# Silu written with tanh, and SBUF laid out anew for the first loads of two stages

## What was changed

Silu of a chunk was one ScalarE activation. Now ScalarE computes t = tanh(u/2) and VectorE forms (t + 1) * u, which is twice silu(u); the copy of the transformed chunk scales by 0.0625 instead of 0.125 to make up for it. The next chunk's matmuls into `pU` wait for VectorE's step (`vSi`).

The SBUF tensors of all three stages are declared in another order, which sets what lies over what. The single function that waited for a whole stage is split: `computed` waits for the engines' work, `kv_free` for K, V and the folded W2 being stored, `stored` for all stores. The GpSimd queue now starts the first K, V, normalized x, mask and weight loads of the middle part while Q is still being projected, and the first Q load once its store has landed. In the output stage it loads four groups of the hidden layer and the first three W2 tiles once the earlier stores of the hidden layer have landed. Semaphores are split accordingly. The diff, cut to its core:

```diff
-        p1_end = _projections(nc, blk, d)
-        p2_end = _attention_and_hidden(nc, blk, d, p1_end)
-        _output(nc, blk, d, p2_end)
+        p1 = _projections(nc, blk, d)
+        p2 = _attention_and_hidden(nc, blk, d, p1)
+        _output(nc, blk, d, p2)
...
+        done = Names()
+
+        def computed(e):
 
             e.wait_ge(tK, 192)
+            e.wait_ge(aK, 192)
+            e.wait_ge(vV, 128)
+            e.wait_ge(vXt, 64)
+            e.wait_ge(aA2, 256)
+
+        def kv_free(e):
+
             e.wait_ge(tV, 128)
-            e.wait_ge(tA, 256)
             e.wait_ge(vXt, 64)
-            e.wait_ge(vV, 128)
-            e.wait_ge(aK, 192)
-            e.wait_ge(aA2, 256)
+            e.wait_ge(aSd, 32)
+            e.wait_ge(vLn, LN * 32)
             e.wait_ge(xnst, 128)
-            e.wait_ge(w2st[0], 64 * 16)
-            e.wait_ge(w2st[1], 64 * 16)
+            for i in range(2):
+                e.wait_ge(w2st[i], 64 * 16)
+                e.wait_ge(vst[i], 16 * 64)
+            for i in range(4):
+                e.wait_ge(kst[i], 32 * 16)
+
+        def q0_stored(e):
+
+            m = 128 + 48
+            e.wait_ge(kst[m % 4], 16 * (m // 4 + 1))
...
-        cM = sb("cM", [128, 2, 256], BF16)
+
+
+        sP = [sb(f"sP{l}", [128, 4, 1024 * (l + 1)], BF16) for l in range(3)]
+        sPT = sb("sPT", [128, 4, 2, 512], BF16)
+        sSil = sb("sSil", [128, 2, 512], F32)
+        sHb = sb("sHb", [128, 2, 512], BF16)
+        sA = sb("sA", [128, 2, 512], BF16)
         sK = sb("sK", [128, 2, SEQ], BF16)
         sV = sb("sV", [128, 2, 32, DH], BF16)
         sQ = sb("sQ", [128, 2, 4, 512], BF16)
-        sP = [sb(f"sP{l}", [128, 4, 1024 * (l + 1)], BF16) for l in range(4)]
-        sPT = sb("sPT", [128, 4, 2, 512], BF16)
+        sW13 = sb("sW13", [128, 3, 2 * D], BF16)
+        sP.append(sb("sP3", [128, 4, 4096], BF16))
+        sHe = sb("sHe", [128, 4, 512], BF16)
+        sXc = sb("sXc", [128, 2, NDC, 512], BF16)
+        cM = sb("cM", [128, 2, 256], BF16)
...
                 if l == 0 and k == 0:
-                    e.wait_ge(ld[h % 2], 48 * (h // 2 + 1))
+                    if h == 0:
+                        e.wait_ge(ldk0, 32)
+                    else:
+                        e.wait_ge(ldk[h % 2], 32 * ((h + 1) // 2))
...
+                        e.wait_ge(vSi, n)
...
+            def silu(n):
+
+                e.wait_ge(aTh, n + 1)
+                e.scalar_tensor_tensor(out=sSil[:, n % 2, :], in0=sSil[:, n % 2, :], scalar=1.0,
+                                       in1=pU[:], op0=ALU.add, op1=ALU.mult).then_inc(vSi, 1)
+
             def product(n):
                 e.wait_ge(tG, n + 1)
-                e.wait_ge(aSi, n + 1)
+                e.wait_ge(vSi, n + 1)
                 if n >= 2:
                     e.wait_ge(tH, n - 1)
                 e.tensor_tensor(out=sHb[:, n % 2, :], in0=pG[:], in1=sSil[:, n % 2, :],
...
-            def silu(n):
+            def tanh(n):
                 e.wait_ge(tU, n + 1)
                 if n >= 2:
                     e.wait_ge(vMu, n - 1)
-                e.activation(out=sSil[:, n % 2, :], in_=pU[:], func=AF.Silu).then_inc(aSi, 1)
+                e.activation(out=sSil[:, n % 2, :], in_=pU[:], func=AF.Tanh,
+                             scale=0.5).then_inc(aTh, 1)
 
             def h64(n):
                 e.wait_ge(tH, n + 1)
+                if n == 0:
+                    p1.stored(e)
                 if n >= 4:
                     e.wait_ge(hst[n % 4], 16 * (n // 4))
                 e.activation(out=sHe[:, n % 4, :], in_=pH, func=AF.Copy,
-                             scale=0.125).then_inc(aH, 1)
+                             scale=0.0625).then_inc(aH, 1)
...
         def gpsimd(e):
-            p1_end(e)
-            for v in range(2 * NU):
+
+            def w13_load(v):
                 if v >= 3:
                     e.wait_ge(tG, 2 * (v - 2))
                 e.dma_start(out=sW13[:, v % 3, :],
                             in_=d.w13[v % NU, :, :]).then_inc(w13l[v % 3], 16)
+
+
+            p1.kv_free(e)
+            e.dma_start(out=cM[:], in_=d.amask[:, :, :]).then_inc(mld, 16)
+            e.dma_start(out=sK[:, 0, :], in_=d.KS[0:128, :]).then_inc(ldk0, 16)
+            w13_load(0)
+            for c in range(2):
+                e.dma_start(out=sXc[:, c, :, :],
+                            in_=d.XNT[c, :, :, :]).then_inc(xcl[0][c], 16)
+            e.dma_start(out=sV[:, 0, :, :], in_=d.VS[0, :, :, :]).then_inc(ldv0, 16)
+            for v in range(1, 3):
+                w13_load(v)
+            p1.q0_stored(e)
+            e.dma_start(out=sQ[:, 0, :, :],
+                        in_=d.QS.rearrange("l p h q -> h p l q")[0, :, :, :]).then_inc(ldk0, 16)
+            for v in range(3, 2 * NU):
...
+        def small_free(e):
+
+
+            e.wait_ge(tPV, base[NUN - 1])
+            for i in range(4):
+                e.wait_ge(hst[i], 16 * NT // 8)
+
+        def computed(e):
+
             e.wait_ge(tPV, NB)
-            e.wait_ge(vP, NB)
             e.wait_ge(aA, NUN)
+            e.wait_ge(aH, NT)
+            e.wait_ge(vMu, NT)
...
+        sW2 = sb("sW2", [128, NB2, 4, 512], BF16)
         sH = sb("sH", [128, NU, 1024], BF16)
         sAt = sb("sAt", [128, NH, 1024], BF16)
         sWo = sb("sWo", [128, NH, 512], BF16)
-        sW2 = sb("sW2", [128, NB2, 4, 512], BF16)
         sXo = sb("sXo", [128, NXO, 512], F32)
         sOut = sb("sOut", [128, 2, 512], F32)
...
+            p2.small_free(e)
+            for g in range(NE):
+                e.dma_start(out=sH[:, 4 * g:4 * (g + 1), :],
+                            in_=d.HS.rearrange("u p r -> p u r")
+                            [:, 4 * g:4 * (g + 1), 0:1024]).then_inc(hl[0][g], 16)
+                if g < NB2:
+                    e.dma_start(out=sW2[:, g, :, :],
+                                in_=d.W2F.rearrange("n u p c -> n p u c")
+                                [0, :, 4 * g:4 * (g + 1), 0:512]).then_inc(w2f[g], 16)
```

More of the change, by code:

```diff
@@ L150, in _projections @@
         sXT = sb("sXT", [128, 2, NDC, 512], BF16)
+        sKev = sb("sKev", [128, 4, 512], BF16)
         sX = sb("sX", [128, 2, D], F32)
         sXn = sb("sXn", [128, 2, D], BF16)
+        sVst = sb("sVst", [128, 2, 4, 4, DH], BF16)
         sStat = sb("sStat", [128, 2, 8], F32)
-        sKev = sb("sKev", [128, 4, 512], BF16)
-        sVst = sb("sVst", [128, 2, 4, 4, DH], BF16)
         sW2ld = sb("sW2ld", [128, 3, 2, 512], BF16)
@@ L490, in _projections, with stored, _attention_and_hidden @@
         blk.gpsimd(gpsimd)
-        def end(e):
+        done = Names()
+        def computed(e):
             e.wait_ge(tK, 192)
+            e.wait_ge(aK, 192)
[3 more added lines that the diff above has]
+        def kv_free(e):
             e.wait_ge(tV, 128)
-            e.wait_ge(tA, 256)
             e.wait_ge(vXt, 64)
-            e.wait_ge(vV, 128)
-            e.wait_ge(aK, 192)
-            e.wait_ge(aA2, 256)
+            e.wait_ge(aSd, 32)
+            e.wait_ge(vLn, LN * 32)
             e.wait_ge(xnst, 128)
-            e.wait_ge(w2st[0], 64 * 16)
-            e.wait_ge(w2st[1], 64 * 16)
+            for i in range(2):
[6 more added lines that the diff above has]
+            e.wait_ge(kst[m % 4], 16 * (m // 4 + 1))
+        def stored(e):
+            kv_free(e)
             for i in range(4):
                 e.wait_ge(kst[i], 48 * 16)
[L506 to L512, removed]
+        done.computed, done.kv_free = computed, kv_free
+        done.q0_stored, done.stored = q0_stored, stored
+        return done
+def _attention_and_hidden(nc, blk, d, p1):
     with ExitStack() as es:
@@ L544, in _attention_and_hidden @@
         sSc = sb("sSc", [128, 4, 4, 4], F32)
[L545 to L550, removed]
         pS = [es.enter_context(nc.psum_tensor(f"p3pS{i}", [128, 1024], F32)).ap()
@@ L561, in _attention_and_hidden @@
         mld = S("p3_mld")
-        ld = [S("p3_ld0"), S("p3_ld1")]
+        ldk = [S("p3_ldk0"), S("p3_ldk1")]
+        ldv = [S("p3_ldv0"), S("p3_ldv1")]
+        ldk0 = S("p3_ldk_first")
+        ldv0 = S("p3_ldv_first")
         ast = [S("p3_ast0"), S("p3_ast1")]
@@ L570, in _attention_and_hidden @@
         aA = S("p3_aA")
-        xcl = [S("p3_xcl0"), S("p3_xcl1")]
+        xcl = [[S(f"p3_xcl{half}{c}") for c in range(2)] for half in range(2)]
         w13l = [S(f"p3_w13l{i}") for i in range(3)]
@@ L577, in _attention_and_hidden @@
         tH = S("p3_tH")
-        aSi = S("p3_aSi")
+        aTh = S("p3_aTh")
         aH = S("p3_aH")
+        vSi = S("p3_vSi")
         vMu = S("p3_vMu")
@@ L687, in tensor @@
         def tensor(e):
-            p1_end(e)
+            p1.computed(e)
             e.wait_ge(mld, 16)
@@ L730, in values @@
                 pair_out(e, J)
+                if l == 0 and jp == 0:
+                    if h == 0:
+                        e.wait_ge(ldv0, 16)
+                    else:
+                        e.wait_ge(ldv[h % 2], 16 * ((h + 1) // 2))
```

(62 more changed lines are left out.)

## What the kernel has to compute

```python
xn = _layernorm(x)                                   # over the last axis
# causal attention
q, k, v = split(xn @ w_qkv);  q = q * 128 ** -0.5
attn = softmax(where(causal_mask, mask_value, q @ k.T))
a = (attn @ v) @ w_out
# feed-forward
hidden = silu(xn @ W1.T) * (xn @ W3.T)
hidden = fwht(hidden)                                # Walsh-Hadamard transform, 8192 long
f = hidden @ W2.T
return x + a + f
```

## Where the time went without the edit

| what | value |
|---|---|
| three runs | 5939.9, 6681.8, 6682.1 us (median 6681.8) |
| profiled execution: its own time | 5930.1 us |
| its span (core 0, the slowest; all cores 5906.0 to 5928.5) | 5928.5 us |
| busy over the span: TensorE, ScalarE, VectorE | 87%, 39%, 26% |
| middle part, 2500 to 3600 us: TensorE, ScalarE, VectorE busy | 896, 637, 400 us |
| granted TensorE clock, 1400 to 2500, 2500 to 3600, 3600 to 4600 us | 0.92, 0.93, 0.93 |
| granted TensorE clock, 4900 to 5929 us | 1.00 |
| ScalarE table loads at the exp of the scores (L885) and at silu (L920) | 236 and 253, 1.28 us each |

### One profiled run, no edit

One profiled execution on the slowest core, in us unless ns is written; L12 is line 12 of the kernel. 1 busy time (PEld: TensorE's weight loads), 2 busy tenths in 40 slices (PEclk: granted clock), 3 DMA queues, 4 the chain that ended last, 5 costly groups with the idle time before them and its releaser, 6 DMA issues.

```text
span 5928.5 us, 73776 instructions; the slowest of 8 cores (5906.0 to 5928.5 us)
## 1 busy us (share of the span) xinstructions
PE 5134.0 (87%) x26496; PEld 2439.0 (41%) x26496; DVE 1560.1 (26%) x2545; ACT 2314.0 (39%) x3339; POOL 160.8 (3%) x303
## 2 busy tenths in 40 slices
PE   5999999978888888888888888888888789999999
PEld 2444444434333443433433434343444334444444
DVE  3222221004333333333333333333333300000000
ACT  1133332116555555555555555555555510000000
POOL 0001110000000000000000000000000000000000
PEclk9999999989999999999999999999999999999999
DMA  9289887233323323323333322332332254364333
GB/s 201 77 174 177 173 183 156 83 96 68 77 48 76 71 50 74 71 54 70 77 76 77 71 57 68 77 69 56 70 77 48 51 191 128 107 202 146 110 109 94
DMA packets 311231, 583.86 MB, mean 98 GB/s; under 512 B 23776, under 2 KB 212320, under 8 KB 281952
## 3 DMA queue, kind: packets, MB, share of 16 engines
q0 software_dynamic: 41264, 201.44, 21.1%
q1 hardware_dynamic: 269616, 377.69, 19.9%
HBM read 637.86 MB, written 150.99 MB: 133 GB/s over the span
## 4 chain that ended last, share of the span: by engine, by line
PE 74%; ACT 10%; DVE 6%; issue 5%; DMA 4%; SPq 0%; ACTq 0%; another core or an unknown queue 0%; DVEq 0%
PE p3pG L754 15%; PE p4pF L1071 14%; PE p3pU L754 10%; PE pMM L277 7%; PE pMM L268 6%; PE p3pTT L722 5%; DVE sNM L791 5%; PE p3pO L734 4%; PE p3pS L704 4%; PE pMM L287 4%; PE p4pF L1079 4%; ACT L920 3%; ACT sP L885 3%; ACT sHe L926 2%; ACT sSil L920 1%
## 5 line engine op out<-in xcount | busy, mean ns | idle before, releaser
L791 DVE TENSOR_REDUCE sNM<-p3pS 128x1 f32<-128x1024 f32 (+3 forms) x640 | 680.0, 1063 | 2022.0 <-PE p3pS L704 1118.6
L754 PE MATMUL p3pG<-sXc,sW 128*128 128x512 bf16 x4096 | 1105.1, 418 | 0.0
L754 PE MATMUL p3pU<-sXc,sW 128*128 128x512 bf16 x4096 | 1012.6, 380 | 7.3 <-DMA sXc<-XNT 7.2
L722 PE MATMUL p3pTT<-cIdB,sP 128*128 128x128 bf16 x4352 | 373.9, 229 | 631.3 <-ACT sHe L926 612.0
L1071 PE MATMUL p4pF<-sW,sH 128*128 128x512 bf16 x4096 | 889.0, 380 | 25.1 <-DMA sW<-W2F 25.1
L885 ACT ACTIVATE sP<-p3pS,sNM 128x1024 bf16<-128x1024 f32 (+3 forms) x640 | 631.0, 986 | 612.5 <-DVE sNM L791 588.2
L754 PEld LDWEIGHTS p3pG<-sXc,sW 128*128 128x128 bf16 x4096 | 437.6, 107 | 567.1 <-issue 201.2
L722 PEld LDWEIGHTS p3pTT<-cIdB,sP 128*128 128x128 bf16 x4352 | 297.6, 102 | 844.3 <-issue 759.4
L1071 PEld LDWEIGHTS p4pF<-sW,sH 128*128 128x128 bf16 x4096 | 401.4, 98 | 511.3 <-issue 30.7
L754 PEld LDWEIGHTS p3pU<-sXc,sW 128*128 128x128 bf16 x4096 | 399.2, 98 | 448.0 <-issue 12.4
L885 ACT ACT_TABLE_LOAD x236 | 302.8, 1283 | 548.9 <-DVE sNM L791 546.8
(11 more groups left out here) (56 smaller groups left out, 2779.8 us busy)
## 6 DMA issues: line engine op xcount, KB each, us to landing
sW<-w POOLq DMA_DIRECT2D x128, 1024.0 KB, 8.2
sW<-W2F SPq DMA_DIRECT2D x128, 512.0 KB, 3.9
sX<-xf SPq DMA_DIRECT2D x32, 1024.0 KB, 10.2
sW2ld<-w POOLq DMA_DIRECT2D x128, 256.0 KB, 6.5
W2F<-sW2ev SPq DMA_DIRECT2D x128, 256.0 KB, 6.1
HS<-sHe SPq DMA_DIRECT2D x256, 128.0 KB, 1.8
sH<-HS SPq DMA_DIRECT2D x32, 1024.0 KB, 6.8
VS<-sVst SPq DMA_DIRECT2D x128, 128.0 KB, 6.0
```

Of the source, the lines that this page charges most:

```text
L722: ins = e.transpose(pTT[:, sub, 128 * i:128 * (i + 1)], sP[l][:, i, 128 * jb:128 * (jb + 1)], d.cIdB[:])
L754: ins = e.matmul(p[:], sW13[:, v % 3, c0:c0 + 128], sXc[:, c, dc, :], start=(dc == 0), stop=(dc == NDC - 1))
L791: e.reduce_max(sNM[:, l, i, s:s + 1], pS[B % 2][:, 0:width(l, i, s)], axis=AX.X, negate=True).then_inc(vNM, 1)
```

## Measured

The edit saved 7.1% of the run time.

The changed kernel took 5518.74 and 5520.14 us where the kernel before took 5939.9 and 5944.2 us: 0.9289 of the time, 95% interval 0.9249 to 0.9329, so faster by about 7%. Predicted were 5460 us.

What follows compares the result with a forecast made beforehand. TensorE was taken to bound the middle stage, held up by waits for ScalarE's copy. From 5930 us, minus 220 (waits), minus 200 (clock) and minus 50 (starts of stages) made 5460 us, range 5330 to 5620.

Steps and rivals of the forecast that it cites:

- The main cause: Middle stage: TensorE's transposes wait for ScalarE's copy, often behind silu's 1.28 us table load; tanh removes silu's and exp's loads.
- The waits: Middle stage, TensorE waiting for the copy: mean falls from 2.45 to about 1.55 us, 246 waits from 603 to 380: minus 220.
- the prediction's way to a slower kernel: Middle stage: loads stay, ScalarE-VectorE hand-over makes short waits long, 3.07 us each for half of 246; about 6310 us; chance 0.02.
- The clock: Middle stage: granted clock 0.92 to 0.93 loses about 270 us; three quarters come back with most long waits gone: minus 200.
- The starts of stages: Waits of 38.5 us at the middle part's start and 25.1 us at the output's mostly go: minus 50 us.
- VectorE had room: Middle stage: the added multiply goes to VectorE, busy 400 of 1100 us there, so it has room.

## Review

### Why the prediction was right in its mechanism and too large in its sum

**The main cause: confirmed.** The kernel fell from 5940 to 5519 us. Of the 409 us between the profiled executions (means of the cores), 371 lie in the middle part, attention interleaved with the hidden layer, and all but some 14 of these come from one thing: a table load of 1.28 us stood in ScalarE's order ahead of the copy that frees the PSUM bank in which TensorE's next transposes go, and it is gone. With silu's new form alone, SBUF and the first loads as before, the middle part fell from 3456 to 3099 us, against 3085 with the whole change. Tanh uses the table that exp has loaded, so the 253 loads at silu and the 236 at the exp of the scores became one. With sigmoid instead of tanh and all else unchanged the loads came back and the middle part with them, 3085 to 3443 us. With no load but the tanh done three times over, it was 3403 us. With the old silu, all its loads, and only the copy put ahead of silu in ScalarE's order, the kernel before fell to 5562.8 us and its middle part to 3082 us. So it was the delay of the copy, not the load as such and hardly ScalarE's total work (with silu and its loads kept, some 18 us of TensorE's other waits stayed).

The Trainium skill, ScalarE: Activation LUTs, section "Table sets: the hidden batching unit", lists tanh in the set of exp, and sigmoid as the anchor of another; the traces agree, with one load in the middle part for tanh and 253 at the line of the sigmoid. The Trainium skill, same page, section "What ACT_TABLE_LOAD costs", gives about 1283 ns for the load, which is the mean here (1283 ns), plus about 1380 ns of drain, 2.66 us in all for every switch to another set. The traces do not show the drain. In the same chunk, first before and then after the change, silu with its load starts 1.51 us after the read of exp's sum began, tanh 0.09 us, so that a switch delayed ScalarE by 1.42 us:

```profile
2005.48 0.19 ACT L885 ACTIVATION_READ_ACCUMULATOR sP<-p3pS,sNM 128x1 f32 x1
2005.69 1.28 ACT L920 ACT_TABLE_LOAD   x1
2006.99 0.60 ACT L920 ACTIVATE sSil<-p3pU 128x512 f32<-128x512 f32 x1
...
1895.10 0.19 ACT L933 ACTIVATION_READ_ACCUMULATOR sP<-p3pS,sNM 128x1 f32 x1
1895.19 0.59 ACT L968 ACTIVATE sSil<-p3pU 128x512 f32<-128x512 f32 x1
...
1896.41 0.61 PE L755 MATMUL p3pTT<-cIdB,sP 128*128 128x128 bf16 x8 [1.71 <-ACT sHe L977]
```

**The waits were mis-sized: the step that failed.** The prediction took the mean wait for the copy from 2.45 to 1.55 us and counted 220 us. The mean became 1.73 us, 612 to 437 us in 252 waits, a gain of 175. It had read its new mean from two waits: a long one of 3.13 us, less one load, and a short one of 1.32 us. Taking off the load was sound; taking these two for the whole was not. Sorted by what ScalarE did between TensorE's last matmul and the copy, on the slowest core, 123 of the 252 waits had silu and its load there. They fell from 3.67 to 2.24 us in the mean, 1.43 us each; the other 129, with exp alone or nothing ahead, stayed at 1.24. The long wait that had been read was thus below the mean of its kind: it stands behind an exp of 512 columns, while one behind 1024 columns is 4.09 us (at 1364.58 us) and this one of the kernel before, behind 768, is 3.61 us:

```profile
2143.18 0.90 ACT L885 ACTIVATE sP<-p3pS,sNM 128x768 bf16<-128x768 f32 x1 [1.52 <-DVE sNM L791]
...
2146.71 1.01 PE L722 MATMUL p3pTT<-cIdB,sP 128*128 128x128 bf16 x8 [3.61 <-ACT sHe L926]
```

After the change the same three chunks wait 1.71 us (instead of 3.13), 2.19 (instead of 3.61) and 2.67 (instead of 4.09). The two waits that were read have a mean of 2.23 us, not 2.45; the new mean came from them and the old one from the total, so the difference held more than the loads. In the prediction's way to a slower kernel half of 246 waits are the long kind; 123 waits less 1.28 us each would have given 157 us.

**The clock was nearly right, in part by luck.** The prediction took 0.075 of 3570 us, about 270 us, as lost to the lower clock, expected three quarters back, and counted 200 us. Of the 371 us of the middle part, 175 are the wait for the copy and some 18 the other waits of TensorE that shrank (for the VectorE copies, 18.6 to 6.1 us, and for exp, 5.6 us to none); about 180 are left, with the granted clock from 0.92 or 0.93 to 0.99. The mean of the matmuls into `pG`, those that follow the transposes, fell from 418 to 384 ns, 139 us over 4096 of them. Over the whole middle part the granted clock, mean of the cores, rose from 0.933 to 0.989: the share that was lacking, times the length of the part, fell from 232 to 33 us. So the loss was smaller than the 270 us taken, more than three quarters of it came back, and not all of it was time, since TensorE waited for nearly a fifth of the middle part before; these errors offset one another. That the clock follows from the waits, and not from the loads, is seen with the tanh done three times over in the changed kernel: no loads, clock 0.93 to 0.95, and 148 us more in the middle part beyond the longer wait for the copy.

**The starts of stages were over-counted.** Forecast were 50 us. The idle times fell from 36.1 to 1.4 and from 11.9 to 1.7 us, 45 in all. But the prediction counted the whole 25.1 us at the output, and a second wait for W2 stayed: 9.54 us after the change, 8.26 before, each some 128 matmuls into the output; only four of the sixteen groups of the hidden layer and three tiles of W2 come early, which may be why, but no run tested it. The first stage became 9 us longer. Part of this is the early loads' own price: they start at 1073 to 1078 us, among the stores of Q, and ScalarE, which needs the buffers of these stores, waits. The timeline of the changed kernel (TensorE's line in the first stage is L289):

```profile
1094.47 0.60 ACT L388 ACTIVATE sKev<-pMM 128x512 bf16<-128x512 f32 x1 [7.00 <-DMA QS<-sKev]
...
1108.96 8.75 PE L289 MATMUL pMM<-sXT,sWk 128*128 128x512 bf16 x31 [3.18 <-ACT sKev L388]
```

TensorE lost 3.2 to 6.6 us this way on every core of the three kernels with the early loads, and nothing on any core of the three without; no run changed the early loads alone. The rest of the 9 us is within the spread of the cores (1282 to 1300 us in the changed kernel, 1278 to 1301 with the new silu in the old layout) and stays open. With silu's new form alone, in the old layout, the ratio was 0.9394 against 0.9289, so the layout is worth about 1% of the kernel before, some 60 us, in the idle times and in a middle part that begins without a wait for its first x.

**The sum.** From the profiled 5930 us, 470 were to go, a ratio of 0.921; 411 went, and the ratio of the undisturbed executions is 0.9289. The waits for the copy make up 45 us of the difference, the starts with the longer first stage 14; the other waits, with 18 us that were not counted, about make up for what the clock fell short of its 200. The prediction also put the begin of the middle part at 1185 us where it was 1325; that changed its clock term by under 10 us.

**The other side.** The prediction's way to a slower kernel needed the loads to stay and the hand-over to VectorE to lengthen the short waits. With sigmoid in place of tanh the loads stayed. The short waits did not lengthen: those without silu ahead were 1.24 us in the mean there too. But TensorE waited 21.4 us, in 14 waits, for the added VectorE operation (0.68 us, 256 times), which it did not with tanh. The middle part was 3443 us, still 13 us under that of the kernel before; with tanh VectorE had room, as forecast.

### What to carry to other kernels

Where the bottleneck engine waits for a short operation of another engine, read in the timeline what stands ahead of that operation in its engine's order. Moving it forward, a change of a few lines with silu and all its loads kept, gave as much in the middle part here (3456 to 3082 us) as removing the loads. When waits are to lose one of several things ahead of them, count the waits that have it and take its price off those, here 123 of 252; one long and one short row from a timeline are not the mean of all. Count what the shorter waits give back in clock as a term of its own.

### What the runs showed that was not expected

A single wait does not tell whether the matmuls after it run at half rate. In the changed kernel a wait of 2.19 us was followed by eight matmuls in 1.89 us; in the kernel before with the copy first, one of 2.18 us by eight in 3.15 us:

```profile
2010.44 0.54 PE L722 MATMUL p3pTT<-cIdB,sP 128*128 128x128 bf16 x4 [2.18 <-ACT sHe L926]
...
2011.41 3.15 PE L754 MATMUL p3pG<-sXc,sW 128*128 128x512 bf16 x8
```

With the tanh done three times over, 2.84 us of waiting was followed by 1.89 us. Counted on the slowest cores, the granted clock fell to its lower level, from the start of the wait to 3 us behind its end, at 28 of the 45 waits of about 2.2 us in the kernel with the copy first, and at 15 of the 77 waits of 2.2 to 2.9 us in the changed kernel; why the one is so much the more often is open. The totals go together only in the large: waits of 607 to 612 us with a clock of 0.92 to 0.95, waits of 377 to 438 us with 0.98 to 0.99. The kernel with the copy first waited least for the copy, 377 us, and yet had the lower clock of the two, 0.98 against the changed kernel's 0.99 with 437 us. The timings of two neighbouring chunks, as the prediction used them, showed the right sign, but not a rule for one wait.
